# Rows of C reach VectorE by broadcast transfers and a ScalarE copy; the expert blocks are done in another order on TensorE

**Profiler page.** How to read it: one execution, slowest core, us unless ns; L and a number is a source line. 1 busy time by engine, 2 the same in 40 slices (tenths; PEclk the granted TensorE clock), 3 DMA queues, 4 the chain that set the end, 5 groups by cost and what they waited for, 6 DMA issues and landing times. The chain is left out here.

```text
span 7055.6 us, 88414 instructions
## 1 busy us (share of the span) xinstructions
PE 6230.5 (88%) x25412; PEld 3901.4 (55%) x25412; DVE 4180.4 (59%) x5063; ACT 3247.7 (46%) x5905; POOL 5293.3 (75%) x4089
## 2 busy tenths in 40 slices
PE   7999999999999999999998799930399999999999
PEld 3444434444444444444443688820388888888888
DVE  6999989999999999999998377740000000000000
ACT  5565655555565556555654588720022222222222
POOL 6999999999999999999998677637644444444444
PEclk9999999999999999999999999965699999999999
DMA  3333333333333333333333244410255555555554
GB/s 91 116 113 115 109 114 111 117 111 118 108 119 110 114 111 115 110 118 109 112 111 103 72 124 123 124 56 1 90 177 178 179 179 178 179 178 178 173 161 126
DMA packets 469314, 869.97 MB, mean 123 GB/s; under 512 B 72818, under 2 KB 241268, under 8 KB 434352
## 3 DMA queue, kind: packets, MB, share of 16 engines
q1 hardware_dynamic: 353616, 509.92, 23.9%
q0 software_dynamic: 115296, 355.56, 16.8%
HBM read 766.65 MB, written 88.88 MB: 121 GB/s over the span
## 5 line engine op out<-in xcount | busy, mean ns | idle before, releaser
L374 POOL TENSOR_TENSOR m_dbu<-m_du,m_bb 128x1024 f32<-128x1024 f32 x1024 | 2388.6, 2357 | 14.1 <-DVE m_h L643 13.1
L524 ACT ACTIVATE m_decay<-m_delta,m_a_neg 128x512 f32<-128x512 f32 x2048 | 1416.5, 692 | 1522.6 <-DVE m_h L643 1484.6
L771 PE MATMUL m_y_bank<-m_prod,m_ident 128*128 128x512 f32 x4096 | 1968.7, 608 | 158.1 <-POOL m_prod L383 157.5
L771 PEld LDWEIGHTS m_y_bank<-m_prod,m_ident 128*128 128x128 f32 x4096 | 779.4, 194 | 1126.9 <-issue 876.1
L643 DVE TENSOR_TENSOR_SCAN m_h<-m_decay,m_h_end,m_dbu 128x512 f32<-128x512 f32 x1024 | 1258.6, 1267 | 3.5 <-issue 2.6
L1722 DVE TENSOR_SCALAR e_ye<-e_ybank,e_listing 128x256 f32<-128x256 f32 x270 | 118.2, 479 | 1886.6 <-PE e_ybank L1757 1886.6
L643 DVE TENSOR_TENSOR_SCAN m_h<-m_decay,m_dbu 128x512 f32<-128x512 f32 x1024 | 1196.9, 1208 | 32.8 <-POOL m_dbu L374 15.7
L383 POOL TENSOR_TENSOR m_prod<-m_h,m_cb 128x1024 f32<-128x1024 f32 x416 | 978.8, 2353 | 263.1 <-DVE m_h L643 126.5
L1708 ACT ACTIVATE e_a<-e_ubank 128x512 f32<-128x512 f32 x540 | 322.4, 597 | 1542.7 <-PE e_ubank L1748 1542.7
L1757 PE MATMUL e_ybank<-e_w,e_a 128*128 128x256 f32 x4320 | 968.5, 382 | 34.2 <-ACT e_a L1708 34.2
L1748 PE MATMUL e_ubank<-e_xT,e_w 128*128 128x256 f32 x4320 | 956.2, 380 | 1.3 <-ACT e_xT L1699 1.3
(11 more groups left out here) (207 smaller groups left out, 6672.0 us busy)
## 6 DMA issues: line engine op xcount, KB each, us to landing
m_bb<-rows_bc SPq DMA_DIRECT2D x1024, 256.0 KB, 3.5
m_cb<-rows_bc SPq DMA_DIRECT2D x416, 256.0 KB, 3.4
m_xin<-in_x SPq DMA_DIRECT2D x32, 512.0 KB, 5.2
m_xres<-in_x SPq DMA_DIRECT2D x32, 512.0 KB, 5.3
x<-m_xres SPq DMA_DIRECT2D x32, 512.0 KB, 5.1
a_xa<-x SPq DMA_DIRECT2D x64, 256.0 KB, 2.9
a_xr<-x SPq DMA_DIRECT2D x64, 256.0 KB, 3.2
out<-a_out_base SPq DMA_DIRECT2D x64, 256.0 KB, 3.2
```

What stands on the lines that cost most here:

```text
L374: nc.gpsimd.tensor_tensor(dbu[:, slot], du[:, q[1], p * PC:(p + 1) * PC], bb[:, slot].unsqueeze(1).to_broadcast([P, PC, T]), ALU.mult).the ...
L524: nc.scalar.activation(decay[:, cc], delta[:, r, c], ACT.Exp, scale=a_neg[:, c, n:n + 1]).then_inc(decay_done, 1)
L771: ins = nc.tensor.matmul(y_bank[:, cc], ident[:], prod[:, slot, cc], start=False, stop=(n == NS - 1))
```

**Timings so far.**

| | before |
|---|---|
| median of 3 runs | 7056.9 us |
| profiled execution, its own time | 7057.36 us |
| its span | 7055.6 us |
| TensorE busy in the span | 6230.5 us (88%) |
| GpSimd busy | 5293.3 us (75%) |
| VectorE busy | 4180.4 us (59%) |
| ScalarE busy | 3247.7 us (46%) |
| state space stage | about 60 to 3850 us |
| expert stage, steady part | about 5250 to 7000 us |
| one matmul that picks a row of C (L755) | median 381 ns, 574 recorded from 150 to 3750 us |
| landing of a 256 KB broadcast load of B / C | 3.5 / 3.4 us, median |

**Task.**

```python
x = x + mamba(layernorm(x))        # x: 16 sequences x 1024 places x 256
#   in mamba, per sequence, 512 channels d, 16 states n:
#   h[d,n] = h[d,n] * exp(delta[d] * A[d,n]) + delta[d] * u[d] * B[n]
#   y[d]   = sum_n h[d,n] * C[n]
x = x + ffn(layernorm(x))          # attention over 16 heads, then 8 experts, 2 per token:
#   act = gelu(rows @ w1[e]); rows_out = act @ w2[e]; weighted and added to their tokens
```

**Change tried.** In the state space stage the matmul that picks C's row, the bfloat16 parts and the operations that make them go. SyncE loads each row of C that VectorE needs, broadcast to 128 partitions, into one of four SBUF buffers, two units ahead; ScalarE copies it from there into the same PSUM bank, between the two decays of a unit. In the expert stage TensorE does the first group of the next block's first product before the second product of the present block, the transposes come after the second group, and ScalarE takes the transposed rows after that group's Gelu.

```diff
-    C_BUFFERS = 3
+    C_BUFFERS, V_BUFFERS = 3, 4
     C_BUFFER = [2 if k == PU - 1 and PU % 2 else k % 2 for k in range(PU)]
+    V_BUFFER = [3 if k == VU - 1 else k % 3 for k in range(VU)]
...
-        c_parts = sb("c_parts", [R + NS, 2, T], BF16)
-        c_middle = sb("c_middle", [R + NS, T], BF16)
...
+            def load_c_for_vector(q, k):
+                of, j = use_before(V_BUFFER, q, k)
+                wait_then(c_copied, count(of, VU, j + 1))
+                sp.dma_start(cv[:, V_BUFFER[k]], rows_bc[q[1], 1, VECTOR_UNITS[k] % NS].partition_broadcast(P)).then_inc(
+                    cv_loaded[V_BUFFER[k]], 16)
...
+                        if later in VECTOR_UNITS and not (ends and to is not q):
+                            load_c_for_vector(to, VECTOR_UNITS.index(later))
...
 
-                    wait(act, c_picked, count(before(before(q)), VU, VU))
                     wait(act, rows_stored, count(before(before(q)), 32, 32))
-                    nc.scalar.copy(c_parts[R:R + NS, r], bank[R:R + NS])
                     ins = nc.scalar.copy(dbl[:, r], bank)
...
-                if v == MIDDLE_AT:
-                    wait(act, rest_done, count(q, 1, 1))
-                    bank = side_bank[:, bank_of("dbl", 0)]
-                    for dst in (c_middle[R:R + NS], c_parts[32:32 + NS, q[1]]):
-                        nc.scalar.copy(dst, bank[R:R + NS]).then_inc(middle_done, 1)
...
+            def copy_c(q, k):
+                wait(act, cv_loaded[V_BUFFER[k]], count(q, 16 * loads_into(V_BUFFER, k), 16 * loads_into(V_BUFFER, k, k + 1)))
+                wait(act, prod_by_vector, count(q, VU, k))
+                nc.scalar.copy(c_bank[:], cv[:, V_BUFFER[k]]).then_inc(c_copied, 1)
...
                     for cc in range(PC):
                         c = u // NS * PC + cc
+                        to, earlier = unit_at(q, u - 2)
+                        if cc and earlier in VECTOR_UNITS:
+                            copy_c(q, vector_upto(earlier) % VU)
                         wait(act, scan_done, scans_done(q, u - 1, cc))
                         nc.scalar.activation(decay[:, cc], delta[:, r, c], ACT.Exp,
...
-                if v == REST_AT:
-                    wait(dve, prep_taken, count(p, PREPS, prep_done("dbl", 0)))
-                    nc.vector.tensor_tensor(dbl_bank[R:R + NS], dbl_bank[R:R + NS], c_parts[R:R + NS, p[1]],
-                                            ALU.subtract).then_inc(rest_done, 1)
-                if v == LOW_AT:
-                    wait(dve, middle_done, count(p, 2, 2))
-                    nc.vector.tensor_tensor(c_parts[0:NS, p[1]], dbl_bank[R:R + NS], c_middle[R:R + NS],
-                                            ALU.subtract).then_inc(parts_done, 1)
...
-                wait(dve, c_picked, count(q, VU, vector_upto(u)))
+                wait(dve, c_copied, count(q, VU, vector_upto(u)))
...
-                elif uses[k][0] == "dbl":
-                    wait(pe, parts_done, count(after(q), 1, 1))
...
-            def pick_c(q, u):
-
-                k = vector_upto(u)
-                wait(pe, prod_by_vector, count(q, VU, k - 1))
-                if k == 1:
-                    wait(pe, parts_done, count(q, 1, 1))
-                nc.tensor.matmul(c_bank[:], pick[:, u % NS], c_parts[:, q[1]],
-                                 start=True, stop=True).then_inc(c_picked, 1)
...
-                    to, earlier = unit_at(q, u - 1)
-                    if earlier in VECTOR_UNITS and not (first(q) and u == 0):
-                        k = vector_upto(earlier)
-                        if k < VU:
-                            pick_c(to, VECTOR_UNITS[k])
-                        elif not last:
-                            pick_c(after(to), VECTOR_UNITS[0])
...
+    TURN_AT = 1
...
-                if n + 1 < NB:
-                    take_rows(n + 1)
+                    if g == TURN_AT and n + 1 < NB:
+                        take_rows(n + 1)
...
-            turn_rows(0)
-            for n in range(NB):
+            def hidden(n, g):
                 r = n % W_RING
-                wait(pe, w_loaded[r], turns(n, W_RING, 2))
-                wait(pe, t_taken, n + 1)
-                for g in range(UG):
-                    wait(pe, u_taken, n * UG + g - U_RING + 1)
-                    for i in range(PER_U):
-                        c = g * PER_U + i
-                        for k in range(KH):
-                            ins = nc.tensor.matmul(ubank[:, (n * UG + g) % U_RING, i], w1[:, r, k, c * P:(c + 1) * P],
-                                                   xT[:, n % 2, k], start=(k == 0), stop=(k == KH - 1))
-                    ins.then_inc(u_made, 1)
-                if n + 1 < NB:
-                    turn_rows(n + 1)
+                if g == 0:
+                    wait(pe, w_loaded[r], turns(n, W_RING, 2))
+                    wait(pe, t_taken, n + 1)
+                wait(pe, u_taken, n * UG + g - U_RING + 1)
+                for i in range(PER_U):
+                    c = g * PER_U + i
+                    for k in range(KH):
+                        ins = nc.tensor.matmul(ubank[:, (n * UG + g) % U_RING, i], w1[:, r, k, c * P:(c + 1) * P],
+                                               xT[:, n % 2, k], start=(k == 0), stop=(k == KH - 1))
+                ins.then_inc(u_made, 1)
+
+            def result(n):
                 wait(pe, u_taken, (n + 1) * UG)
                 wait(pe, y_taken, n - 1)
                 for j in range(J):
                     for c in range(FC):
-                        ins = nc.tensor.matmul(ybank[:, n % 2, j], a[:, n % 2, c, j * P:(j + 1) * P], w2[:, r, c],
+                        ins = nc.tensor.matmul(ybank[:, n % 2, j], a[:, n % 2, c, j * P:(j + 1) * P], w2[:, n % W_RING, c],
                                                start=(c == 0), stop=(c == FC - 1))
                 ins.then_inc(y_made, 1)
+
+            turn_rows(0)
+            hidden(0, 0)
+            for n in range(NB):
+                for g in range(1, UG):
+                    hidden(n, g)
+                    if g == TURN_AT and n + 1 < NB:
+                        turn_rows(n + 1)
+                if n + 1 < NB:
+                    hidden(n + 1, 0)
+                result(n)
 
 
 def build(nc, t, out):
```

More of the change, by code:

```diff
@@ L107, in mamba_stage @@
     NORMALISE_AT = STATS_AT + 8
-    REST_AT = position_of["dbl", 0] + TAKE
-    MIDDLE_AT = REST_AT + 3
-    LOW_AT = MIDDLE_AT
     STORE_ROWS_AT = (position_of["dbl", 0] + 2 + TAKE) // PC
@@ L120, in bank_of, with loads_into, use_before @@
         return uses.index((kind, i)) % SIDE_BANKS
-    def loads_into(buffer, upto=PU):
-        return sum(C_BUFFER[j] == buffer for j in range(upto))
+    def loads_into(buffers, k, upto=None):
+        return buffers[:upto].count(buffers[k])
+    def use_before(buffers, q, k):
+        same = [j for j in range(len(buffers)) if buffers[j] == buffers[k]]
+        at = same.index(k)
+        return (q, same[at - 1]) if at else (before(q), same[-1])
     def pool_upto(u):
@@ L146, in mamba_stage @@
         skip_diag = sb("skip_diag", [P, CH, P])
-        pick = sb("pick", [R + NS, NS, P], BF16)
         xin = sb("xin", [P, TB, H])
@@ L171, in mamba_stage @@
         cb = sb("cb", [P, C_BUFFERS, T])
+        cv = sb("cv", [P, V_BUFFERS, T])
         dbu = sb("dbu", [P, RING, PC, T])
@@ L206, in mamba_stage @@
         du_done = sem("du_done")
[L207 to L210, removed]
+        c_copied = sem("c_copied")
+        cv_loaded = [sem("cv_loaded%d" % k) for k in range(V_BUFFERS)]
         dbu_done = sem("dbu_done")
@@ L282, in load_c @@
             def load_c(q, k):
[L283 to L287, removed]
+                of, j = use_before(C_BUFFER, q, k)
+                wait_then(prod_by_pool, count(of, PU, j + 1))
                 sp.dma_start(cb[:, C_BUFFER[k]], rows_bc[q[1], 1, POOL_UNITS[k] % NS].partition_broadcast(P)).then_inc(
                     c_loaded[C_BUFFER[k]], 16)
+            def load_c_for_vector(q, k):
[3 more added lines that the diff above has]
+                    cv_loaded[V_BUFFER[k]], 16)
             load_x((0, 0))
@@ L298, in _ @@
                 sp.dma_start(dst, src).then_inc(s_weights, 16)
-            sp.wait_ge(s_const, 7)
+            sp.wait_ge(s_const, 5)
             w_xT = w["x_T"].rearrange("(c p) e -> p c e", p=P)
@@ L306, in _ @@
                 load_b((0, 0), u)
+            load_c_for_vector((0, 0), 0)
             def body(b, last):
@@ L340, in _ @@
             nc.gpsimd.memset(ident[:], 0.0).then_inc(s_const, 1)
-            nc.gpsimd.memset(pick[:], 0.0).then_inc(s_const, 1)
             nc.gpsimd.memset(w_x[:], 0.0).then_inc(s_const, 1)
-            nc.gpsimd.memset(c_parts[:], 0.0).then_inc(s_const, 1)
-            pool.wait_ge(s_const, 7)
+            pool.wait_ge(s_const, 5)
             nc.gpsimd.affine_select(out=ident[:], in_=ident[:], compare_op=ALU.not_equal, fill=1.0,
```

(18 more changed lines are left out.)

**Estimate beforehand.** With three state space engines nearly full, GpSimd was to become the floor there; TensorE was nearly full in the expert stage. 7057 - 120 (state space) - 30 (expert) = 6907 us, range 6835 to 6985 us.

**Effect.** The kernel now needs 2.6% less time.

| | before | after |
|---|---|---|
| median of 4 runs | 7056.98 us (7053.61 to 7061.91) | 6873.69 us (6871.29 to 6878.51) |
| ratio, 95% interval | | 0.9741 (0.9724 to 0.9757) |
| profiled execution, its own time | 7057.36 us | 6878.51 us |
| its span | 7055.6 us | 6876.8 us |
| last VectorE product of the state space stage begins | 3871.6 us | 3758.9 us |

What follows compares the result with a forecast made beforehand.

Steps and rivals of the forecast that it cites:

- both of its terms: Whole kernel: 120 us gained in the state space stage and 30 us in the expert stage.
- GpSimd as the floor: State space stage: GpSimd becomes the floor; its idle time, about 280 us over 3720 us, is all that can be won.
- TensorE with 231 us less: State space stage: without 608 picks of 0.38 us, TensorE should remove most of GpSimd's 121.7 us wait for product buffers.
- Two small VectorE operations per half sequence, about 44 us: State space stage: two small VectorE operations per half sequence counted among the removed work, about 44 us in all.
- Each ScalarE copy stands ahead of a decay that must wait for a later scan anyway: State space stage: 608 added ScalarE copies mostly hide, on an engine that idles 1522.6 us waiting for scans.
- the 420 us that were taken from the decay's 0.69 us: State space stage: 608 ScalarE copies of 128x512, taken as 0.69 us each like the decay, some 420 us.
- The way to the slower side: ScalarE's copies delay decays 0.69 us in half of 608 units: 210 us more on VectorE, about 7120 us; slower 0.05.
- TensorE's 34.2 us of idle time ahead of the second product in 135 blocks: Expert stage: TensorE's wait for the last Gelu; putting the next block's first group between was counted as 30 us.

**Why the prediction was right, and where its terms were not.**

The prediction was 6907 us (6835 to 6985), faster with 0.92; measured were 6873.7 us. The direction and the total came out right, the total with some luck: both of its terms were too small (120 for 164 us, 30 for 66 us), and a stop of VectorE that the prediction didn't have took 49 us back. Without that stop the kernel takes 6824 us, which is below the stated range.

**The main cause.** Three things made the 183 us. (1) VectorE's row of C no longer comes through TensorE's queue: 93 us, the largest part. VectorE's wait for it fell from 185.6 to 42.9 us, and TensorE no longer stands at a pick until VectorE has read the row before; the runs don't separate the two. The 93 us are the difference between 6988 us, with the expert order alone, and 6895 us, with the new way of the rows but the splitting of C and 608 matmuls on zeros put back; as the kernel before took 7054 us beside the one and 7061 us beside the other, it may be up to 100 us. (2) TensorE is rid of 231 us of picks: 73 to 74 us, measured twice by putting 608 matmuls of that size back with no engine waiting for their output (6947 against 6874 us, 6895 against 6821 us). (3) The expert order: 66 us, measured by itself (6988 against 7054 us). From the sum of 233 us, 49 us were given back at the jump of the loop over the sequences; the 1 us that is left says little, as each of the parts is uncertain by several us.

**The prediction took GpSimd as the floor, and a little under half of its 280 us of idle time, 120 us, as the gain of the state space stage: the size hit by luck.** The stage gave 113 to 115 us. Without the stop at the jump (eight small instructions put ahead of the loop) it gives 6988 - 6824 = 164 us, more than half of GpSimd's idle time. The estimate hit because it was low by about as much as the unforeseen stop took. That GpSimd is nearest to a floor was right: it is busy for 1141 us in 1200, the most of the four.

**TensorE with 231 us less was to remove most of the 121.7 us that GpSimd waits for it: the wait went, but not for that reason.** It is gone after the change. But with 233 us of matmuls on zeros put back on TensorE it stays gone, and with the splitting of C put back as well it is 30.8 us (75 to 3770 us):

```profile
POOL m_prod L394 <- PE m_y_bank L782: 30.8, 10, 3.1
```

So at least 90 of the 121.7 us came from something else than the time of the picks. Before the change a pick stood in TensorE's queue until VectorE had read the row before out of the same bank, and the sums that free GpSimd's buffers stood behind it (150 to 4500 us):

```profile
PEld m_c_bank L755 <- DVE m_prod L625: 142.5, 87, 5.1
PE m_c_bank L755 <- DVE m_prod L625: 78.8, 51, 4.2
```

That this wait of the picks was the cause is read from the program and these rows; no run takes it away alone. With the matmuls alone put back their price is paid in VectorE's waits for TensorE's output and y banks (84.2 and 35.5 us, against 76.0 and 11.8 us over the same stage) and in GpSimd's waits for the scans (140.9 against 83.2 us).

**Two small VectorE operations per half sequence, about 44 us, were counted among what is removed, and are worth nothing.** The trace shows 48 us less VectorE work in the stage. The kernel that keeps them takes 6821 us, the one that doesn't 6824 us, both without the long stop at the jump, and their ranges overlap. VectorE is busy for 93% of the stage, but the operations fit into waits that are there anyway.

**Each ScalarE copy stands ahead of a decay that must wait for a later scan anyway, so it was to hide for the most part: the traces agree, though no run measures it alone.** The copy takes 0.59 us, 359 us in all, not the 420 us that were taken from the decay's 0.69 us. ScalarE's idle time ahead of the decays fell from 1522.6 to 916.0 us, and VectorE waits 8.6 us for a decay in the whole stage. The way to the slower side (a late decay in half of the units, 210 us) did not occur.

**TensorE's 34.2 us of idle time ahead of the second product in 135 blocks was counted as 30 us of gain: this step failed, the term was less than half of what was measured.** The new order of the expert stage alone gave 66 us; by the starts of the blocks it is 0.52 us times 135 = 70 us. The 0.25 us per block is idle time between one record's end and the next one's start, and a matmul's record goes on while the next is already running: 0.60 us of four transposes are followed after 0.43 us when nothing waits. So a stop must be read between starts: 0.85 us against 0.43 us from the transposes to the product behind them, and the second product takes 0.11 us less from its start to the next one's (6.90 for 7.01 us). The Trainium skill, "Perfetto Trace Analysis", section "Summary: the profiler window per engine type", says that the end of a TensorE record is an estimate; the overlap of 0.17 us here agrees with reading starts.

**What the prediction did not have: the place of the loop's head.** The change took seven recorded instructions out of VectorE's program ahead of the loop (446 to 439). VectorE's sequencer then ran four instructions behind the jump and stood 4.9 us ahead of the fifth, and the engine idled 6.4 to 8.3 us per jump instead of 1.5 to 3.7. Eight small instructions more ahead of the loop, and none in it, brought the kernel from 6874 to 6824 us. That the place of the head is the cause is shown by that run, and the other kernels agree: all three with the head at record 439 have the second stop in their jumps (2.9 to 5.3 us), and none of the five with it at 445, 446 or 447 has one (under 0.1 us).

That the stop is a wait for program is read from the trace, not shown by a run.
SyncE's longer loop now stands 3.4 us at each jump (0.2 us before), and 19 instruction packets come per sequence (12 before). Both are still so in the kernel with eight instructions more (3.1 to 4.2 us, 19 packets), where VectorE idles 34 us at thirteen jumps against 29 us before the change, so they don't make the long stop. What they cost through other engines stays open: in the run that was to shorten SyncE's loop its stop stayed as it was.

**What to carry to other kernels.**

Where three engines are each above 90% busy, price a removed operation by whose waits it feeds, not by its time: 231 us of TensorE gave 73 us, 48 us of VectorE gave nothing, and a wait of 183 us for a row that came through another engine's queue gave 93 us, together with that engine's own wait at the same place. On TensorE read stops from start to start, not from the idle time between records. In a kernel with a loop, compare the idle time at the jump before and after any edit, also one ahead of the loop, and move the head by a few instructions before judging the edit: here that was 49 us, over a quarter of the whole gain.

**What the runs showed of the hardware.**

- A loop's jump costs an engine by where its head lies in its program: with the same loop, VectorE idled 6.4 to 8.3 us per jump with the head at record 439, and 1.8 to 3.5 us with eight instructions more ahead of it (6874 and 6824 us).
- The number of instruction packets doesn't show whether an engine waits for them. After the change the page has 350 (255 before), and it has 350 as well with the eight instructions that took the second stop away:

```profile
q14 instruction: 350, 2.87, 0.1%
```

- With 608 more broadcast loads of 256 KB the transfer share went from 0.37 to 0.51, the median landing of B's rows from 3.5 to 3.7 us and GpSimd's 1024 input terms from 2388.6 to 2395.0 us in all: little beside the rest.
